# Bonus sums of a recurrence with the products of r and k as the stationary operand

**Profiler page.** The page is one execution under the profiler, slowest core; times in us unless marked ns, Lnnn a source line. Parts: engine busy times, 40 slices in busy tenths (PEclk is TensorE's granted clock), DMA queues, the critical chain, the costliest instruction groups (busy, mean ns, idle before and its releaser), DMA issues. The chain is left out here.

```text
span 3227.6 us, 61454 instructions
## 1 busy us (share of the span) xinstructions
PE 3011.4 (93%) x22368; PEld 2350.4 (73%) x22368; DVE 1892.7 (59%) x2578; ACT 1240.5 (38%) x2109; POOL 966.1 (30%) x685
## 2 busy tenths in 40 slices
PE   5886899999999999989999769999999999889999
PEld 2231688888888888868888657777777778678887
DVE  6994654564445655565455267777777777433332
ACT  4775222232222322222222166666666666322221
POOL 1100434433333344433333122332323323022121
PEclk9997899999999999999999879999999999999999
DMA  7554634363335433353332333444444444322221
GB/s 221 187 192 158 191 120 125 123 180 121 123 122 155 147 117 123 125 152 123 122 122 84 108 119 112 131 129 133 123 135 121 138 132 127 122 95 84 85 91 65
DMA packets 332951, 418.17 MB, mean 130 GB/s; under 512 B 33761, under 2 KB 199137, under 8 KB 332737
## 3 DMA queue, kind: packets, MB, share of 16 engines
q1 hardware_dynamic: 332736, 415.04, 40.8%
HBM read 270.77 MB, written 142.61 MB: 128 GB/s over the span
## 5 line engine op out<-in xcount | busy, mean ns | idle before, releaser
L733 POOL TENSOR_TENSOR p_xx<-p_h 128x512 f32<-128x512 f32 x256 | 393.9, 1539 | 944.8 <-DVE p_prod L797 854.4
L918 PE MATMUL p_out<-p_hi,p_whi 128*128 128x512 f32 x1536 | 602.3, 392 | 15.2 <-DVE p_lo L789 12.2
L918 PE MATMUL p_out<-p_lo,p_whi 128*128 128x512 f32 x1536 | 603.0, 393 | 0.0
L918 PE MATMUL p_out<-p_hi,p_wlo 128*128 128x512 f32 x1536 | 602.0, 392 | 0.0
L797 DVE SCALAR_TENSOR_TENSOR p_prod<-p_mix,p_maa,p_xx 128x512 f32<-128x512 f32 x256 | 192.0, 750 | 633.9 <-issue 473.1
L868 ACT ACTIVATE p_stage<-p_out 128x512 f32<-128x512 f32 x256 | 153.2, 598 | 817.7 <-PE p_out L918 817.7
L1361 ACT COPY r_rbd<-r_rb 64x512 f32<-64x512 f32 x448 | 282.6, 631 | 318.5 <-DVE r_rb L1220 300.1
L1173 POOL TENSOR_TENSOR r_kb<-r_kb,r_decays 128x512 f32<-128x512 f32 x192 | 228.9, 1192 | 565.0 <-PE r_a L1530 471.3
L789 DVE TENSOR_TENSOR p_lo<-p_xf,p_hi 128x512 fp32r<-128x512 f32 x256 | 367.0, 1442 | 0.1
L918 PEld LDWEIGHTS p_out<-p_hi,p_whi 128*128 128x128 f32 x1536 | 290.1, 189 | 79.8 <-DVE p_lo L789 13.3
L918 PEld LDWEIGHTS p_out<-p_hi,p_wlo 128*128 128x128 f32 x1536 | 290.1, 189 | 64.0
(11 more groups left out here) (135 smaller groups left out, 4976.0 us busy)
## 6 DMA issues: line engine op xcount, KB each, us to landing
p_h<-hT SPq DMA_DIRECT2D x256, 256.5 KB, 2.9
p_factor<-in_factors SPq DMA_DIRECT2D x128, 256.0 KB, 2.9
n_x<-in_hidden SPq DMA_DIRECT2D x32, 512.0 KB, 6.4
hT<-n_h SPq DMA_DIRECT2D x64, 256.0 KB, 2.5
wT<-n_stage SPq DMA_DIRECT2D x64, 256.0 KB, 2.0
kT<-p_stage SPq DMA_DIRECT2D x64, 256.0 KB, 2.1
rT<-p_stage SPq DMA_DIRECT2D x64, 256.0 KB, 2.1
gT<-p_stage SPq DMA_DIRECT2D x64, 256.0 KB, 2.1
```

The costliest lines, as they stand in the source:

```text
L733: pool.tensor_tensor(xx[:, b % 2, :], h[:, b, 0:WIN], h[:, b, 1:WIN + 1], ALU.subtract).then_inc(xx_ready.sem, 1)
L918: mm = pe.matmul(ps_out[n % 4][:], left, right, start=b == 0 and xs is hi and ws is w_hi, stop=b == CB - 1 and xs is lo)
```

**Starting point.**

- time, median of 3 runs: 3231.55 us (3226.67 to 3237.58)
- the profiled execution's own time: 3229.41 us
- its span in the profile: 3227.6 us
- TensorE matmuls busy (PE): 3011.4 us, 93%
- TensorE weight loads busy (PEld, overlaps PE): 2350.4 us, 73%
- VectorE busy (DVE): 1892.7 us, 59%
- ScalarE busy (ACT): 1240.5 us, 38%
- GpSimd busy (POOL): 966.1 us, 30%
- DMA, mean rate: 130 GB/s

**Computes.**

```python
def step(S, inputs):
    r_t, k_t, v_t, w_t = inputs
    kv = k_t[..., :, None] * v_t[..., None, :]
    out_t = jnp.einsum('bhn,bhnm->bhm', r_t, u[None, :, :, None] * kv + S)
    S = kv + w_t[..., :, None] * S
    return (S, out_t)
```

**Modification.** Before, the bonus was the stationary operand, 32 columns for each block of channels (all but two of them zero), and the products rk of r and k were streamed, 128 tokens in one matmul; four blocks went to four groups of 32 rows in PSUM, so that the sums stood there with heads on the partitions. ScalarE copied them to `turned`, TensorE transposed that, and ScalarE copied the useful columns to `dsb` in two instructions. Now rk of a block is the stationary operand, and the two columns of the bonus are streamed: each matmul writes two columns of the sums with tokens on the partitions. The transpose and its copy are gone, one copy of 128x16 goes to `dsb`, and the bonus is loaded by two DMA transfers for four.

```diff
--- before.py
+++ after.py
@@ -953,18 +953,16 @@
         sig, sem = phase.counter, phase.semaphore
         HALF = CHUNK // 2
         GB = CB // 2
-        QUAD = 32
         LOW = 6
 
         ident = sb("ident", [P, P])
         masks = sb("masks", [P, LOW + 2, HALF // 2], I32)
-        bonus = sb("bonus", [P, CB, QUAD])
+        bonus = sb("bonus", [P, CB, 2])
         gam, bet = sb("gam", [P, CB]), sb("bet", [P, CB])
         rb, kb, wb, vb, rbd, decays, at = shared
         gb = sb("gb", [P, CB, CHUNK])
         near = sb("near", [P, H, HALF])
         rk = sb("rk", [P, CB, CHUNK])
-        turned = sb("turned", [P, CHUNK])
         dsb = sb("dsb", [P, H])
         kt = sb("kt", [P, C])
         state = sb("state", [P, 2, CB, HEAD])
@@ -990,7 +988,7 @@
         stored = sig("stored", 16)
         passed = sem("passed")
 
-        d_done = sig("d_done", 2)
+        d_done = sig("d_done")
         a_done = sig("a_done", LEVELS)
         nt_done = sig("nt_done", 2)
         kt_done = sig("kt_done", 2)
@@ -1011,7 +1009,7 @@
         ylo_done = sig("ylo_done")
         x1_done = sig("x1_done", 2)
 
-        d_copied = sig("d_copied", 2)
+        d_copied = sig("d_copied")
         near_done = sig("near_done")
         wide_done = sig("wide_done")
         rbd_done = sig("rbd_done", LEVELS)
@@ -1022,7 +1020,7 @@
         kt_copied = sig("kt_copied", 2)
 
         k_done = sig("k_done", LEVELS)
-        N_CONSTS = 16 * 8
+        N_CONSTS = 16 * 6
         N_ZEROED = 5
         block = ctx.enter_context(nc.Block())
 
@@ -1096,9 +1094,7 @@
                 with nc.allow_non_contiguous_dma(reason="vectors of channels"):
                     u = faaaa.rearrange("(b j) n -> j n b", j=2)
                     for j in range(2):
-                        for half in range(2):
-                            sp.dma_start(bonus[HEAD * j:HEAD * (j + 1), GB * half:GB * half + GB, 2 * half + j],
-                                         u[j][:, GB * half:GB * half + GB]).then_inc(consts, 16)
+                        sp.dma_start(bonus[HEAD * j:HEAD * (j + 1), :, j], u[j]).then_inc(consts, 16)
                     sp.dma_start(ident[:], ident_dram).then_inc(consts, 16)
                     sp.dma_start(gam[:], columns(gamma)).then_inc(consts, 16)
                     sp.dma_start(bet[:], columns(beta)).then_inc(consts, 16)
@@ -1204,7 +1200,7 @@
                 q = (parity + of) % 2
                 dve.wait_ge(kw_loaded[q], 32 * (use_of(pair, parity, of) + 1))
                 dve.wait_ge(r_loaded[q], 16 * (use_of(pair, parity, of) + 1))
-                dve.wait_ge(d_done.sem, d_done.now(i + of - 1, 0))
+                dve.wait_ge(d_done.sem, d_done.now(i + of - 1))
                 dve.tensor_tensor(rk[:], rb[:, q], kb[:, q], ALU.mult).then_inc(rk_done.sem, 1)
 
             def scale_r(i, parity, l):
@@ -1368,19 +1364,9 @@
 
             def copy_sums(i):
 
-                act.wait_ge(d_done.sem, d_done.now(i, 0))
-                act.wait_ge(d_done.sem, d_done.now(i - 1))
-                act.copy(turned[:], bank_of(SUMS)[:, :CHUNK]).then_inc(d_copied.sem, 1)
-
-            def copy_turned(i):
-
                 act.wait_ge(d_done.sem, d_done.now(i))
                 act.wait_ge(diag_done.sem, diag_done.now(i - 1))
-                src = bank_of(SUMS)[:, CHUNK:CHUNK + P].rearrange("p (j r) -> p j r", j=GB)
-                for half in range(2):
-                    copied = act.copy(dsb[:, H // 2 * half:H // 2 * half + H // 2].rearrange("p (j m) -> p j m", m=2),
-                                      src[:, :, 2 * half:2 * half + 2])
-                copied.then_inc(d_copied.sem, 1)
+                act.copy(dsb[:], bank_of(SUMS)[:, :H]).then_inc(d_copied.sem, 1)
 
             def spread_near(i, parity):
 
@@ -1449,7 +1435,6 @@
                     y_high(i, parity)
                 if has(i):
                     place_r(i, parity, 2)
-                    copy_turned(i)
                     place_r(i, parity, 3)
                     place_r(i, parity, 4)
                 if has(i, 1):
@@ -1489,17 +1474,9 @@
                     pe.wait_ge(consts, N_CONSTS)
                 pe.wait_ge(rk_done.sem, rk_done.now(i))
                 pe.wait_ge(cp_done.sem, cp_done.now(i - 1, 4))
-                for half in range(2):
-                    for j in range(GB):
-                        b = GB * half + j
-                        mm = pe.matmul(bank_of(SUMS)[QUAD * j:QUAD * j + QUAD, :CHUNK], bonus[:, b, :], rk[:, b, :],
-                                       start=half == 0, stop=half == 1)
+                for b in range(CB):
+                    mm = pe.matmul(bank_of(SUMS)[:, 2 * b:2 * b + 2], rk[:, b, :], bonus[:, b, :], start=True, stop=True)
                 mm.then_inc(d_done.sem, 1)
-
-            def turn_sums(i):
-
-                pe.wait_ge(d_copied.sem, d_copied.now(i, 0))
-                pe.transpose(bank_of(SUMS)[:, CHUNK:CHUNK + P], turned[:], ident[:]).then_inc(d_done.sem, 1)
 
             def wait_bank(i, l):
 
@@ -1629,8 +1606,6 @@
                     if l == 0 and has(i, 1):
                         turn_keys(i, parity, 0)
                         turn_keys(i, parity, 1)
-                    if l == 1 and has(i):
-                        turn_sums(i)
                     if l in (1, 2) and has(i, 1):
                         outputs(i, pair, parity, l - 1)
                     if l == 3 and has(i, 2):
```

**Forecast.** The prediction took TensorE to bound the recurrence: +4.8 us over 32 chunks, less 4.1 us swallowed by the loop's standstills, about +1 us in sum. It forecast 3233 us, range 3225 to 3248.

**Effect.** New time over old: 1.0074, so slower.

| | before | after |
|---|---|---|
| time, median | 3231.55 us | 3254.74 us (3252.51 to 3259.49) |
| ratio | | 1.0074, 95% interval 1.0057 to 1.009 |
| profiled execution: its time, its span | 3229.41, 3227.6 us | 3259.49, 3257.7 us |
| TensorE matmuls busy | 3011.4 us | 3060.7 us |
| TensorE weight loads busy | 2350.4 us | 2407.0 us |

The kernel after is slower by 23.2 us, 0.74%. In the two profiled executions the recurrence, from the start of the first bonus sums to that of the last, took 898.8 us before and 922.3 us after, 23.4 us more, as much as the medians differ by. The two profiled spans differ by 30.1 us; of the other 6.7 us, 5.6 lie ahead of the recurrence, where the code is the same. The profiled execution after was the slowest of its five.

The account below looks back on a forecast made before the run.

Parts of the forecast that it names:

- TensorE sets the pace, so its time counts one to one: Recurrence: TensorE idles only 22.8 us of 800, 10.6 for ScalarE, so its time was counted per chunk, 32 times.
- 16 loads of 128 columns cost 0.055 us each: New bonus sums: weight load sets the pitch, 0.88 us for 16 records, read from the group on rb and state.
- The old sums cost 0.47 us, the transpose 0.26: Work replaced per chunk: 16 records of bonus sums at 0.47 us, and TensorE's transpose of them at 0.26 us.
- The term as a whole: TensorE per chunk: new sums less old sums and transpose, 0.88 - 0.47 - 0.26 = +0.15 us, +4.8 us for 32 chunks.
- A standstill of 1.70 us once per pass swallows slower matmuls ahead of it, 4 us in all: Within the sums, after 13 records: code arrives at a fixed time after the jump; 0.34 us swallowed, times 12, -4.1 us.
- ScalarE's copies are off the path: Copies ScalarE loses gain nothing: the level reusing the bank starts with 0.36 us of idle time that no copy ended.
- Strongest way to the other side: full loads at 0.115 us, 35 us less some 12 swallowed, 3255 us: Rival for the sums: loads cost as much as transposes of keys, 1.84 us for 16, +1.1 per chunk; slower had chance 0.22.

**Why the prediction was wrong.**

**The main cause.** Forecast were 3233 us, 3225 to 3248; measured were 3254.74 us. The products of r and k as stationary operand have to be loaded, 128 columns for each matmul, and nothing hides the load: a record of the sums takes 0.112 us from start to start where the old sums, four of them side by side on a quarter of the array's columns each, took 0.03. With the transpose saved that is +0.95 us per undisturbed chunk (27.60 to 28.55 us). Written out without the loop, the two kernels took 3202.68 and 3227.40 us: 24.7 us, the bare price, without standstills and drops of the clock. In the kernels with the loop the difference is nearly the same, 23.2 us, but by two further effects that nearly cancel: in the profiled executions the loop's 24 chunks have +22.8 us of bare price, -15 us of standstill behind the loop's jump (the slower sums swallow 11 of them, the rest goes with the place of the loop in the code), and +13 us from stretches in which TensorE ran at half its clock; some 2.6 us more come outside the loop.

**"TensorE sets the pace, so its time counts one to one": right for 28 of the 32 chunks.** With the recurrence written out without its loop, 24 chunks of the kernel after are TensorE work from end to end (685.49 us busy of 685.49), and 0.95 us a chunk reach the end. The first four chunks, which wait for other work, took 123.3 us for 122.9, so that the price is paid 28 times and not 32.

**"16 loads of 128 columns cost 0.055 us each": wrong; this step failed.** The figure was read from the matmuls on rb and the state, which also load 128 columns. But those alternate between the upper and the lower 64 rows of the array, and two neighbours overlap: in the trace they start 6 to 7 ns apart, the next two about 105 ns later. A row of the profile that gives 16 records in 1.11 us does not say how many ran at once. Full loads took twice as long: 1.81 us for the sums, where the prediction had 0.88. Two changes show that it was the load. With 64 streamed columns for 2 the sums took 1.84 us, so streaming cost next to nothing; with each load cut into two of 64 columns for the two halves of the array, 32 records took 0.98 us, and the chunk went from 28.55 to 27.65 us. The Trainium skill, "TensorE: Matmul & The Clock Gate", section "LDWEIGHTS (loading the stationary operand)", gives columns / 1.2 in ns whatever the number of rows, by which 107 ns is the estimate for 128 columns; the trace agrees at the full clock, with 0.112 us from start to start, and differs at the half clock, with 0.21. "TensorEngine Tiling (Array Packing)", section "Key Properties", in the Trainium skill, says that different tiles (parts of the array) can load and multiply in parallel; the trace agrees, with 32 loads of 64 columns, on the two halves of the columns in turn, in 0.98 us.

**"The old sums cost 0.47 us, the transpose 0.26": nearly right.** The sums in one piece took 0.58 us up to the next group, which started 0.21 us after their last record. The term as a whole was +0.15 us a chunk in the prediction and +0.95 measured.

**"A standstill of 1.70 us once per pass swallows slower matmuls ahead of it, 4 us in all": the mechanism was right, the size was not.** The jump back is what TensorE waits for: without the loop there is no standstill at all. In the kernel before it stood behind the 13th record of the sums and went on 7.0 to 7.5 us after the jump; in the kernel after with 12 instructions put ahead of the loop, so that the loop lies where it lay before, TensorE stood behind the 13th record again and went on 7.2 to 7.7 us after the jump. So the end is fixed in time to within 0.7 us, and what the sums take longer ahead of it is mostly free. As those 13 records took 1.08 us longer and not 0.34, the standstills of the eleven jumps (not twelve: the first pass has none) fell by 11 us, from 27 to 16. In the kernel after itself they are 12 us; the last 4 us go with the place of the loop in the code, which the prediction did not count.

**"ScalarE's copies are off the path": right.** Level 2 began with the same 0.36 us of idle time, and ScalarE's new copy waited for TensorE.

**"Strongest way to the other side: full loads at 0.115 us, 35 us less some 12 swallowed, 3255 us": the first step came out; that the total fits is luck.** A record of the sums took 0.112 us, but the bare price 24.7 us and not 35, the standstills 15 us less, only 11 of them swallowed, and 13 us of clock, of which the prediction knew nothing, made up the sum. The row for this case was in hand (transposes of keys with full loads, 0.115 us a record) and was the nearer one: the same array, the same 128x128 load.

**The clock: not foreseen.** In the profile after, in five of the eleven passes of the loop behind a jump back, TensorE's clock fell from 2.4 to 1.2 GHz, 0.5 to 1.2 us after the sums began, and cost 3.15 us each (31.70 for 28.55 us a chunk, granted clock 0.89). Ahead of each fall TensorE had stood for 1.2 to 1.95 us from start to start behind the jump, and then streamed two columns per load of 128. Both play a part. With 64 streamed columns for 2 no pass fell, five standstills of 1.24 to 1.95 us included, and the loop took 16 us less; the time was 10.7 us above the kernel before and not 23.2. Written out without the loop, with two columns and no standstill, none of the same 24 chunks fell. With 12 instructions put ahead of the loop, which brought a second standstill into the sums, all eleven fell. But neither is the whole condition: one standstill of 1.82 us with two columns was not followed by a fall, and in the kernel before, which streams 128 columns for each load of 32, one pass of eleven fell, too, behind a standstill of 1.98 us and for about half as long (granted clock 0.95 over that chunk). What decides in a single pass stays open.

**What to carry to other kernels.**

Before two operands of a matmul change places, count the columns that have to be loaded: a full load of 128 columns for two streamed ones costs the load, and in this kernel loads were hidden only by long streams (the projection's matmuls, 512 streamed columns for a full load, start 0.23 us apart) or by neighbours on other parts of the array. Read a pitch (the time from the start of one record to that of the next) only from a row whose tile form is the same as that of the new matmul, 128*128 for 128*128. Look at the granted clock of each pass of a loop, not at the mean over the stage: here it dropped more often with two streamed columns behind a standstill, and streaming zeros that cost next to nothing held it up.

**What the runs showed of the hardware that was not expected.**

- More work made the kernel faster: 64 streamed columns for 2, 62 of them zeros, took the loop from 713.31 to 697.30 us, and the time from 23.2 to 10.7 us above the kernel before.
- 12 instructions that do nothing, far ahead of the loop, took the loop from 713.31 to 729.52 us in the profiles, by where the standstill then fell and what the clock did after it. The medians say less: 32.2 us above the kernel before for 23.2, with intervals that overlap.
- Loads for the two halves of the array's columns overlap: cut in two of 64 columns each, the same weights went in in 0.98 us for 1.81, and the kernel with these loads took 3220.57 us, 0.9957 of the kernel before.
- A jump back of the loop cost the kernel before about 2.5 us each time, 27 us in all; written out, the same kernel took 3202.68 us, ratio 0.9901.
